# Six row tiles in nine of ten positions, and ScalarE's sigmoids at other places among its row fetches

### What is the reference?

```python
def dice(x, alpha):
    norm = (x - x.mean(axis=0)) / jnp.sqrt(x.var(axis=0, ddof=1) + EPS)
    p = jax.nn.sigmoid(norm)
    return alpha * x * (1.0 - p) + x * p
behaviors = x[:, :-1]                       # x: 16384 x 201 ids, behaviors 16384 x 200
mask = (behaviors > 0).astype(jnp.float32)[..., None]
query = emb[x[:, -1]]                       # emb: 100001 x 64, float32
ub = emb[behaviors] * mask
q = jnp.broadcast_to(query[:, None, :], ub.shape)
feat = jnp.concatenate([q, ub, q - ub, q * ub], axis=-1)
h = dice(feat @ au_W1 + au_b1, au_a1)       # 256 -> 32, statistics over the batch
h = dice(h @ au_W2 + au_b2, au_a2)          # 32 -> 16
score = h @ au_W3 + au_b3
interest = (ub * score * mask).sum(axis=1)
comb = jnp.concatenate([interest, query], axis=-1)
m = jax.nn.relu(comb @ mlp_W1 + mlp_b1)
m = jax.nn.relu(m @ mlp_W2 + mlp_b2)
out = jax.nn.sigmoid((m @ mlp_W3 + mlp_b3)[:, 0])
```

### Which lines change?

`ROW_TILES`, the tiles of a position that are fetched by rows, goes from (6, 5) to six in nine positions and five in the tenth, and all loops over positions have ten in their body where they had two. ScalarE issues two groups before the first two sigmoids where it issued one, one group before the next two as before, three before the last two where it issued two, and the rest behind them. The waits count accordingly.

```diff
-ROW_TILES = (6, 5)
+ROW_TILES = (6, 6, 6, 6, 6, 6, 6, 6, 6, 5)
+PERIOD = len(ROW_TILES)
...
-            with nc.Fori(0, S // 2, engines=[mybir.EngineType.SP], hint_back_edge=True) as i:
-                for par in range(2):
-                    s = 2 * i + par
+            with nc.Fori(0, S // PERIOD, engines=[mybir.EngineType.SP], hint_back_edge=True) as i:
+                for j in range(PERIOD):
+                    s = PERIOD * i + j
+                    par = j % 2
 
                     sp.dma_start(sp_ids[:, 1 - par, :], byte_ids[bass.ds(s + 1, 1), 0:LIST_HALF]
                                  ).then_inc(sp_ids_loaded[1 - par], 16)
                     sp.wait_ge(ids_ready, s + 1)
                     sp.dma_start(ids_raw[:, par, :], ids[s + LOOKAHEAD]).then_inc(ids_loaded[par], 16)
                     sp.wait_ge(rows_free, s + 1)
-                    sp.wait_ge(sp_ids_loaded[par], 16 * i + 16)
                     sp.sem_inc(sp_begun, 1)
-                    for g in range(GROUPS[par]):
+                    sp.wait_ge(sp_ids_loaded[par], (8 * PERIOD) * i + 16 * (j // 2 + 1))
+                    sp.sem_inc(sp_begun, 1)
+                    for g in range(GROUPS[j]):
                         _, starts = nc.values_load_multi_w_load_instructions(
                             sp_ids[0:1, par, g * GROUP:(g + 1) * GROUP],
                             engines=[mybir.EngineType.SP], min_val=0, max_val=(V - 1) * ROW,
                             skip_runtime_bounds_check_because="VectorE clamps every id to the table")
                         for n, start in enumerate(starts):
-                            lane, t = divmod(g * GROUP + n, ROW_TILES[par])
-                            sp.dma_start(rows[lane:lane + 1, par, POOL_TILES[par] + t, :].bitcast(U8),
+                            lane, t = divmod(g * GROUP + n, ROW_TILES[j])
+                            sp.dma_start(rows[lane:lane + 1, par, POOL_TILES[j] + t, :].bitcast(U8),
                                          table_bytes[bass.ds(start, ROW)].rearrange("(a b) -> a b", a=1)
                                          ).then_inc(sp_gathered[par][g], 16)
...
-            with nc.Fori(0, S // 2, engines=[mybir.EngineType.Pool], hint_back_edge=True) as i:
-                for par in range(2):
-                    pool.wait_ge(rows_free, 2 * i + par + 1)
-                    pool.wait_ge(ids_ready, 2 * i + par + 1)
+            with nc.Fori(0, S // PERIOD, engines=[mybir.EngineType.Pool], hint_back_edge=True) as i:
+                for j in range(PERIOD):
+                    par = j % 2
+                    pool.wait_ge(rows_free, PERIOD * i + j + 1)
+                    pool.wait_ge(ids_ready, PERIOD * i + j + 1)
                     pool.sem_inc(gather_begun, 1)
-                    for t in range(POOL_TILES[par]):
+                    for t in range(POOL_TILES[j]):
                         pool.indirect_dma_start(rows[:, par, t, :], None, masked_emb,
                                                 bass.IndirectOffsetOnAxis(ids_ok[:, par, t:t + 1], 0)
                                                 ).then_inc(gathered[par][t // CHUNK_TILES], 16)
...
-            def step(i, par):
-                s = 2 * i + par
+            def step(i, j):
+                s = PERIOD * i + j
+                par = j % 2
+
+                def by_now(rows_of):
+
+                    every = sum(rows_of(k) for k in range(par, PERIOD, 2))
+                    return i * (16 * every) + 16 * sum(rows_of(k) for k in range(par, j + 1, 2))
...
                 for c in range(CHUNKS):
                     if c < CHUNKS - 1:
-                        pe.wait_ge(gathered[par][c], (i + 1) * (16 * CHUNK_TILES))
+                        pe.wait_ge(gathered[par][c], by_now(lambda k: CHUNK_TILES))
                     else:
-                        pe.wait_ge(gathered[par][c], (i + 1) * (16 * (CHUNK_TILES - ROW_TILES[par])))
-                        for q in sp_gathered[par]:
-                            pe.wait_ge(q, (i + 1) * (16 * GROUP))
-                        for q in act_gathered[par]:
-                            pe.wait_ge(q, (i + 1) * (16 * GROUP))
+                        pe.wait_ge(gathered[par][c], by_now(lambda k: CHUNK_TILES - ROW_TILES[k]))
+                        for g in range(GROUPS[j]):
+                            pe.wait_ge(sp_gathered[par][g], by_now(lambda k: GROUP if g < GROUPS[k] else 0))
+                            pe.wait_ge(act_gathered[par][g], by_now(lambda k: GROUP if g < GROUPS[k] else 0))
...
@@ -489,48 +498,51 @@
                 sigmoid(1, s, 0, z2)
                 sigmoid(1, s, 1, z2)
 
-            def fetch_list(s, par, count):
-                act.wait_ge(rows_free, s + 1)
-                act.wait_ge(act_ids_loaded[par], 16 * count)
-                act.sem_inc(act_begun, 1)
-
-            def fetch(par, groups):
-                for g in groups:
+            def fetch(j, first, end):
+                par = j % 2
+                for g in range(first, end):
                     _, starts = nc.values_load_multi_w_load_instructions(
                         act_ids[0:1, par, g * GROUP:(g + 1) * GROUP],
                         engines=[mybir.EngineType.Activation], min_val=0, max_val=(V - 1) * ROW,
                         skip_runtime_bounds_check_because="VectorE clamps every id to the table")
                     for n, start in enumerate(starts):
-                        lane, t = divmod(HALF[par] + g * GROUP + n, ROW_TILES[par])
-                        act.dma_start(rows[lane:lane + 1, par, POOL_TILES[par] + t, :].bitcast(U8),
+                        lane, t = divmod(HALF[j] + g * GROUP + n, ROW_TILES[j])
+                        act.dma_start(rows[lane:lane + 1, par, POOL_TILES[j] + t, :].bitcast(U8),
                                       table_bytes[bass.ds(start, ROW)].rearrange("(a b) -> a b", a=1)
                                       ).then_inc(act_gathered[par][g], 16)
 
-            def step(s, par, count, another):
-
-
+            def step(i, j, another=True):
+
+
+                s, par, coming = PERIOD * i + j, j % 2, (j + 1) % PERIOD
                 if another:
                     act.dma_start(act_ids[:, par, :], byte_ids[bass.ds(s + 2, 1), LIST_HALF:2 * LIST_HALF]
                                   ).then_inc(act_ids_loaded[par], 16)
-                fetch_list(s + 1, 1 - par, count)
-                fetch(1 - par, range(0, 1))
+                act.wait_ge(rows_free, s + 2)
+                act.sem_inc(act_begun, 1)
+                act.wait_ge(act_ids_loaded[1 - par], (8 * PERIOD) * i + 16 * ((j + 1) // 2 + 1))
+                act.sem_inc(act_begun, 1)
+                fetch(coming, 0, 2)
                 sigmoids1_early(s)
-                fetch(1 - par, range(1, 2))
+                fetch(coming, 2, 3)
                 sigmoids1_late(s)
-                fetch(1 - par, range(2, 4))
+                fetch(coming, 3, 6)
                 sigmoids2(s)
-                fetch(1 - par, range(4, GROUPS[1 - par]))
+                fetch(coming, 6, GROUPS[coming])
 
             for s in range(2):
                 act.dma_start(act_ids[:, s, :], byte_ids[s:s + 1, LIST_HALF:2 * LIST_HALF]
                               ).then_inc(act_ids_loaded[s], 16)
             act.wait_ge(table_ready, 32)
-            fetch_list(0, 0, 1)
-            fetch(0, range(GROUPS[0]))
-            with nc.Fori(0, S // 2 - 1, engines=[mybir.EngineType.Activation], hint_back_edge=True) as i:
-                step(2 * i, 0, i + 1, True)
-                step(2 * i + 1, 1, i + 2, True)
-            step(S - 2, 0, S // 2, False)
+            act.wait_ge(rows_free, 1)
+            act.wait_ge(act_ids_loaded[0], 16)
+            act.sem_inc(act_begun, 1)
+            fetch(0, 0, GROUPS[0])
+            with nc.Fori(0, S // PERIOD - 1, engines=[mybir.EngineType.Activation], hint_back_edge=True) as i:
+                for j in range(PERIOD):
+                    step(i, j)
+            for j in range(PERIOD - 1):
+                step(S // PERIOD - 1, j, j < PERIOD - 2)
             for sigmoids in (sigmoids1_early, sigmoids1_late, sigmoids2):
                 sigmoids(S - 1)
...
-    for par, n in enumerate(ROW_TILES):
-        listed = ids[par::2, :, -n:].reshape(-1, 2, n * P // 2)
-        row_ids[par::2, :, :n * P // 2] = listed
+    for j, n in enumerate(ROW_TILES):
+        row_ids[j::PERIOD, :, :n * P // 2] = ids[j::PERIOD, :, -n:].reshape(-1, 2, n * P // 2)
```

More of the change, by code:

```diff
@@ L61, in din_kernel @@
     UNBIAS = float(B) / float(B - 1)
-    assert 2 * D == P and 4 * H1 == P and 8 * H2 == P and S % 2 == 0
+    assert 2 * D == P and 4 * H1 == P and 8 * H2 == P and S % PERIOD == 0 and PERIOD % 2 == 0
     with ExitStack() as ctx:
@@ L170, in din_kernel @@
         sp_begun = sem("sp_begun")
-        sp_gathered = [[sem(f"sp_gathered{p}_{g}") for g in range(GROUPS[p])] for p in range(2)]
```

(9 more changed lines are left out.)

### Where does the old version spend its time?

The page is one execution under the profiler, slowest core; times in us unless marked ns, Lnnn a source line. Parts: engine busy times, 40 slices in busy tenths (PEclk is TensorE's granted clock), DMA queues, the critical chain, the costliest instruction groups (busy, mean ns, idle before and its releaser), DMA issues.

```text
span 30891.6 us, 440032 instructions
## 1 busy us (share of the span) xinstructions
PE 13548.6 (44%) x37184; PEld 5706.3 (18%) x37184; DVE 15382.2 (50%) x27225; ACT 1567.4 (5%) x1365; POOL 23237.8 (75%) x24632
## 2 busy tenths in 40 slices
PE   3444444444444444444444444444444444444444
PEld 1111111111111111111111111111111111111112
DVE  3454545454545454545545444545454545454544
ACT  0000000000000000000000000000000000000000
POOL 7777777777777777777777777777777777777776
PEclk7666666666666666666666666666666666666666
DMA  3222222222222222222222222222222222222221
GB/s 64 29 29 29 29 29 29 29 29 29 29 29 29 29 29 29 29 29 29 29 29 29 29 29 29 29 29 29 29 29 29 29 29 29 29 29 29 29 29 24
DMA packets 1106964, 911.88 MB, mean 30 GB/s; under 512 B 682259, under 2 KB 709156, under 8 KB 1103460
## 3 DMA queue, kind: packets, MB, share of 16 engines
q0 software_dynamic: 788096, 808.59, 14.8%
q10 hardware_dynamic: 141618, 44.21, 3.2%
q1 hardware_dynamic: 174146, 33.60, 3.2%
HBM read 883.56 MB, written 26.29 MB: 29 GB/s over the span
## 4 chain that ended last, share of the span: by engine, by line
POOL 75%; issue 25%; PE 0%; POOLq 0%; DVE 0%; DMA 0%; ACT 0%; DVEq 0%
POOL rows L310 75%; POOL interest L299 0%; PE score_ps L435 0%; PE stat_ps L428 0%; PE z_ps L420 0%; PE z_ps L422 0%; POOLq L304 0%; PE turned L322 0%; POOLq L308 0%; PE score_ps L407 0%; DVE turned L666 0%; PE z_ps L360 0%; PE z_ps L396 0%; DVE gate L671 0%; POOLq L306 0%
## 5 line engine op out<-in xcount | busy, mean ns | idle before, releaser
L310 POOL DMA_INDIRECT rows<-masked_emb,ids_ok x24500 | 23116.2, 944 | 7479.7 <-issue 7479.7
L612 DVE COPY featT<-turned 128x512 f32<-128x512 f32 x3200 | 2209.0, 690 | 9606.8 <-PE turned L322 9393.7
L360 PE MATMUL z_ps<-featT,w_row 128*64 128x512 f32 x6400 | 4362.0, 788 | 4251.0 <-DVE featT L612 4251.0
L322 PE MATMUL turned<-ident,rows 128*128 128x128 f32 x12800 | 2674.7, 349 | 5427.9 <-DMA rows<-masked_emb,ids_ok 4904.7
L362 PE MATMUL z_ps<-prodT,wparts 128*64 128x512 f32 x6400 | 3959.4, 719 | 0.0
L322 PEld LDWEIGHTS turned<-ident,rows 128*128 128x128 f32 x12800 | 1817.9, 177 | 8373.9 <-DMA rows<-masked_emb,ids_ok 6104.7
L396 PE MATMUL z_ps<-gate,w 128*64 128x512 f32 x3200 | 1679.0, 1037 | 3470.2 <-DVE hidden L682 2346.6
L407 PE MATMUL score_ps<-w,hidden 128*128 128x8 f32 x6400 | 1399.2, 362 | 2569.3 <-DVE hidden L671 2569.3
L666 DVE TENSOR_SCALAR turned<-turned,one_minus,alphas 128x1024 f32<-128x1024 f32 x600 | 810.8, 1351 | 3443.5 <-ACT turned L473 3443.5
L711 DVE TENSOR_TENSOR z_ps<-rows,score_ps 128x512 f32<-128x512 f32 x3200 | 2206.6, 695 | 103.7
L613 DVE TENSOR_TENSOR prodT<-turned,queryT 128x512 f32<-128x512 f32 x3200 | 2176.0, 680 | 0.0
(11 more groups left out here) (62 smaller groups left out, 4974.2 us busy)
## 6 DMA issues: line engine op xcount, KB each, us to landing
rows<-masked_emb SPq DMA_DIRECT2D x70400, 0.2 KB
rows<-masked_emb ACTq DMA_DIRECT2D x70400, 0.2 KB
rows<-masked_emb,ids_ok POOLq DMA_INDIRECT x24500, 3.4
masked_emb<-emb ACTq DMA_DIRECT2D x1, 25000.0 KB
ids_raw<-ids SPq DMA_DIRECT2D x202, 64.0 KB
sp_ids<-byte_ids SPq DMA_DIRECT2D x201, 1.5 KB
act_ids<-byte_ids ACTq DMA_DIRECT2D x200, 1.5 KB
interest<-emb,query_ids POOLq DMA_INDIRECT x128
```

The source lines that it names most:

```text
L310: pool.indirect_dma_start(rows[:, par, t, :], None, masked_emb, bass.IndirectOffsetOnAxis(ids_ok[:, par, t:t + 1], 0)).then_inc(gathered[p ...
L322: last = pe.transpose(turned[:, c % 2, r * P:(r + 1) * P], src[:, 2 * r:2 * r + 2, :].rearrange("p t d -> p (t d)"), ident[:, :])
L360: pe.matmul(z, w_row[:, :], featT[:, c % RING, :], start=True, stop=False)
L612: dve.tensor_copy(featT[:, c % RING, :], turned[:, c % 2, :]).then_inc(chunk_copied, 1)
```

### How fast was the old version?

| | |
|---|---|
| median of three | 30894.34 us (30894.19 to 30894.82) |
| profiled execution, its time / its span | 30893.4 / 30891.6 us |
| GpSimd busy | 23237.8 us (75%) |
| VectorE busy | 15382.2 us (50%) |
| TensorE matmuls busy | 13548.6 us (44%) |
| ScalarE busy | 1567.4 us (5%) |
| chain that ended last | GpSimd 75%, issue 25% |
| DMA | 30 GB/s over the span |

### Faster or slower?

Slower: a run takes 5.2% more time than it did.

The changed kernel takes 32508.65 us (32505.52 to 32510.78, four runs) where the kernel before took 30894.58 us on the same chip: 1.0522 times as long, 95% interval 1.0509 to 1.0536, 1,614 us or 8.1 us a position. The forecast was 30,795 us.

A forecast was written before the change was run, and what follows sets the result against it. GpSimd's gathers, 1.2488 us a tile, were taken to bound the kernel, the other engines keeping up. 80 tiles fewer save 99.9 us: 30894.3 - 99.9 = 30794.4 us, predicted as 30,795 us, range 30,780 to 30,850 us.

The forecast's parts named there:

- The gain on GpSimd: GpSimd's gathers over 200 positions: 80 tiles fewer at 1.2488 us each, 99.9 us, all on the path that sets the end.
- The other engines only have to keep up: ScalarE's and SyncE's lists in ten positions: 1505.7 us and 1513.8 us, both under GpSimd's 1524.8 us.
- Shift, which the sigmoids wait for, comes 20 us behind ScalarE's list of rows: ScalarE's list: two groups with their starts' loads take about 25.6 us and should hide shift's 20 us, so the wait goes.
- The sigmoids end later and the rows come free later: Row buffers: sigmoids end some 20 us later, yet GpSimd, which had no wait for a free buffer, gets none.
- The strongest way to slower: ScalarE: rows land later, shift 31 us behind the list, some 5 us wait a position, about 31,410 us; chance of slower 0.06.

### Why was the prediction wrong?

**The main cause.** The fetches of single rows by SyncE and ScalarE pass through one common server that takes one 256-byte row in 0.213 to 0.214 us, and the change asked more of it than it can do. 140,800 rows of before needed 0.2133 x 140,800 = 30,030 us in a loop of 30,596 us: 98% full. 151,040 rows need 32,213 us, and with the 296 us outside the loop that is the measured 32,509 us. The 0.2133 us is itself taken from the changed kernel's time; what bears it out are the other kernels and the packets. Four more kernels over the limit had 0.214 (one group ahead of the sigmoids), 0.214 (5.7 row tiles), 0.213 (three groups ahead) and 0.213 us a row (GpSimd with a quarter of its bytes), while ScalarE's mean wait for shift ranged from 5.5 to 11.6 us a position. With 5.7 row tiles in the mean instead of 5.9 the kernel took 1.0199 times the time before instead of 1.0522; from the changed kernel's rate 1.0181 had been forecast for it. In the kernel before, too, the packets show about 0.21 us a row wherever at least 20 rows waited, and in the changed kernel 0.213 us whether GpSimd was gathering or standing still.

**The gain on GpSimd** was forecast as 80 tiles x 1.2488 = 99.9 us. This was right: with every fourth row fetch left out, the kernel took 30800.54 us against 30894.36 us beside it, 93.8 us less. It was overrun, not mis-sized: in the changed kernel GpSimd waits 1712.1 us for free buffers, which come late because the rows land late.

**"The other engines only have to keep up", 1505.7 us on ScalarE and 1513.8 us on SyncE against 1524.8 us.** This is the step that failed. The issue times were nearly right (154.0 us for ScalarE's list, its half of a position's row fetches, without its wait where 153.1 was forecast, 152.0 us in the mean for SyncE's 384 rows where 150.4 was), but they were taken for the whole cost of a row. What both engines issue into has a capacity of its own, and the sum had no term for it: 9 x 768 + 640 = 7,552 rows x 0.2133 = 1,611 us in ten positions, against 1,524.8 us of GpSimd.

**Shift, which the sigmoids wait for, comes 20 us behind ScalarE's list of rows, and two groups, 25.6 us of issue, hide it.** This step missed as well. Shift came 36.1 us behind the list in the stretch read, since its last rows took 24.6 us to land. The 20 us were read at one load and carried to a higher one. But the wait that remained, 9.4 us a position in the mean, was a symptom; in the kernel before it had been 12.3 us, and GpSimd bounded all the same. With one group ahead of the sigmoids it was 11.6 us and the time 1.0527 times before, with three groups 5.5 us and 1.0493 times, while SyncE's lists of 384 rows went from 152 to 160 us.

**The sigmoids end later and the rows come free later, but GpSimd gets no wait for it.** At the load of before this holds: with the new places and the old 5.5 row tiles the kernel took exactly the time before, 30961.74 us both, interval of the ratio 0.999 to 1.001.

**The strongest way to slower** that the prediction gave, rows landing later, pointed at the right sign with 31,410 us, though it still took the landing for a delay and not for a limit. It had 5 us of ScalarE's waiting for its price, where full use of the server gives 8.1 us a position; its chance, 0.06, was far too small.

**What could have been read before.** These are the two row queues on the page of the kernel before:

```profile
q10 hardware_dynamic: 141618, 44.21, 3.2%
q1 hardware_dynamic: 174146, 33.60, 3.2%
```

3.2% of 16 DMA engines is 51% of one engine, or 102% for both queues; and 141,618 packets on one queue for 70,400 rows are two packets a row, one of data. With a quarter of the rows gone and no queueing these shares were 0.6% and 0.5%, so most of the 3.2% was waiting in line already. The packets of before said so too: where no row waited, a 256-byte one took about 16 ns, and in the mean over all rows 120 to 124 ns, while the delay from issue to packet climbed from 0.9 to over 7 us within a list. The Trainium skill, "DMA: Bandwidth & Descriptors", section "Why a DMA increments its semaphore by 16 and not by 1", says that a DMA may run on fewer than 16 engines, one included, and that SyncE's and ScalarE's DMAs take the lowest-numbered ones. A row whose data are a single packet takes one engine, and by that rule it is the same one for all rows of both queues. The packets agree, with one of 256 bytes for each row and the same delay on both queues; which engine carried them isn't in the trace, so that it is one DMA engine is an inference, and that there is one common server is what the runs show.

**Left open:** what the 0.213 us of a row consist of, and what the server is. GpSimd's traffic is no part of that time: with a quarter of its bytes the kernel took the same time (1.0525 times before), and while GpSimd stood still in the changed kernel the rows went no faster. The kernels with 5.7 row tiles, with three groups ahead and with a quarter of GpSimd's bytes ran once each.

### What carries over to other kernels?

When two engines issue many tiny DMAs, issue time is one limit and the service of the DMAs another. Before adding more, compare the delay from issue to packet at the start and at the end of a burst: if it grows while both queues issue and shrinks only in a pause, the server is slower than the issue, and its rate is the rows that it takes in a stretch with rows waiting, divided by that time. Judge a wait by its mean over many positions; a single stretch can show twice as much. A queue hides this until the pauses are gone, and then shows it as someone else's wait, so that shortening that wait moves it elsewhere and gains little (0.3% here).

### What did the runs show of the hardware?

- 256-byte row fetches from two queues were served at one row in 0.213 to 0.214 us in all, with GpSimd's gathers beside them or without, while each engine issues one in about 0.39 us (150.4 us for 384).
- From issue to its packet a row took 0.9 us without queueing and up to about 25 us with it; near that delay SyncE's issue of 384 rows stretched from 150 to 160 us. For some 45 us both queues could issue a row in 0.195 us together before the delay rose above 0.9 us.
- The packets' share in the table of queues contains the waiting: 3.7% with 75,520 rows on the queue, 0.6% with 56,640, where nothing waited.
